# Two weight conversions and one weight load moved from the outer layer's end into the first softmax

**Trace summary.** One profiled execution on the slowest core, in us unless ns is written; L12 is line 12 of the kernel. 1 busy time (PEld: TensorE's weight loads), 2 busy tenths in 40 slices (PEclk: granted clock), 3 DMA queues, 4 the chain that ended last, 5 costly groups with the idle time before them and its releaser, 6 DMA issues.

```text
span 2922.0 us, 44225 instructions; the slowest of 8 cores (2880.7 to 2922.0 us)
## 1 busy us (share of the span) xinstructions
PE 2236.4 (77%) x13582; PEld 1137.1 (39%) x13756; DVE 1354.1 (46%) x2817; ACT 964.0 (33%) x1948; POOL 372.5 (13%) x433
## 2 busy tenths in 40 slices
PE   2268564367877977978878769779888897988988
PEld 1134222133533533534435335235444453534444
DVE  3469464155344345353452543453645536363541
ACT  2223233243333334233332333242333433333320
POOL 0032222000021020010110200101202011020202
PEclk9679777676998989989989879789999999999999
DMA  7979999521462472633616415235234161533423
GB/s 161 197 149 122 147 172 146 101 91 37 129 140 69 153 144 60 198 84 100 170 50 188 114 46 173 91 121 190 84 112 150 62 197 58 158 116 92 154 86 127
DMA packets 125081, 360.85 MB, mean 123 GB/s; under 512 B 20710, under 2 KB 40678, under 8 KB 122616
## 3 DMA queue, kind: packets, MB, share of 16 engines
q1 hardware_dynamic: 100664, 239.41, 27.2%
q0 software_dynamic: 24192, 118.61, 21.0%
HBM read 342.13 MB, written 96.31 MB: 150 GB/s over the span
## 4 chain that ended last, share of the span: by engine, by line
PE 52%; DMA 15%; DVE 10%; issue 8%; ACT 7%; DVEq 5%; SPq 1%; POOL 1%; ACTq 0%; another core or an unknown queue 0%; POOLq 0%
PE pg L1192 23%; PE pg L1205 9%; PE pv L1146 4%; PE pt L1133 3%; PE pa L1161 3%; DMA xT_sp<-xfT 3%; DMA wqkvb<-xs 3%; DVEq L1499 3%; DMA x_sp<-x2r 3%; DMA x2r<-xs 2%; PE pa L1122 2%; PE pa L1096 2%; DVE hT L1560 2%; DMA rs<-mid_sp 2%; DMA xTb<-xT_sp 2%
## 5 line engine op out<-in xcount | busy, mean ns | idle before, releaser
L1192 PE MATMUL pg<-hT,w1r 128*128 128x384 bf16 (+1 forms) x4224 | 697.2, 328 | 15.5 <-ACT gl L1344 8.6
L1192 PEld LDWEIGHTS pg<-hT,w1r 128*128 128x128 bf16 x4224 | 412.0, 98 | 300.2 <-issue 30.3
L1205 PE MATMUL pg<-w2s,ms 128*128 128x512 bf16 (+1 forms) x1567 | 467.9, 405 | 15.6 <-DVE ms L1569 8.8
L1324 ACT ACTIVATE pr<-pa,ng 128x640 bf16<-128x640 f32 (+4 forms) x304 | 229.4, 755 | 622.2 <-DVE ng L1490 600.5
L1569 DVE SCALAR_TENSOR_TENSOR ms<-pg,b1b,gl 128x384 bf16<-128x384 f32 (+1 forms) x264 | 163.3, 618 | 528.9 <-PE pg L1192 517.9
L1344 ACT ACTIVATE gl<-pg,b1b 128x384 bf16<-128x384 f32 (+1 forms) x264 | 153.6, 582 | 524.1 <-PE pg L1192 524.0
L1490 DVE TENSOR_REDUCE ng<-pa 128x1 f32<-128x640 f32 (+4 forms) x304 | 234.4, 771 | 187.4 <-PE pa L1125 184.8
L1096 PE MATMUL pa<-xTb,wqkvb 128*128 128x384 bf16 (+2 forms) x928 | 170.1, 331 | 97.6 <-DMA xTb<-xT_sp 69.4
L955 POOL TENSOR_TENSOR rs<-rs,b2b 128x512 f32<-128x512 f32 (+1 forms) x76 | 96.6, 1273 | 1012.2 <-DMA rs<-mid_sp 1011.3
L1146 PE MATMUL pv<-pT,vring 128*64 128x128 bf16 (+1 forms) x1408 | 148.7, 241 | 90.0 <-DVE pT L1509 81.0
L1146 PEld LDWEIGHTS pv<-pT,vring 128*64 128x64 bf16 x1408 | 98.6, 120 | 222.7 <-issue 220.9
(11 more groups left out here) (137 smaller groups left out, 2433.4 us busy)
## 6 DMA issues: line engine op xcount, KB each, us to landing
w1r<-w1b_sp SPq DMA_DIRECT2D x264, 512.0 KB, 4.3
w1b_sp<-w POOLq DMA_DIRECT2D x14, 1536.0 KB, 19.3
mid_sp<-xin POOLq DMA_DIRECT2D x72, 256.0 KB, 2.6
rs<-mid_sp SPq DMA_DIRECT2D x72, 256.0 KB
wqkvb<-xs SPq DMA_DIRECT2D x32, 512.0 KB, 7.5
x2r<-xs SPq DMA_DIRECT2D x22, 512.0 KB, 17.1
xTb<-xT_sp SPq DMA_DIRECT2D x26, 384.0 KB, 4.8
x_sp<-x2r POOLq DMA_DIRECT2D x18, 512.0 KB, 18.5
```

The costliest lines, as they stand in the source:

```text
L1192: mm = t.matmul(pg[:, 512 * q:512 * q + w], w1r[n % RW1][:, 1024 * q + 128 * c:1024 * q + 128 * c + 128], hT[:, 388 * c + c0:388 * c + c0 ...
L1205: mm = t.matmul(pg[0:X.m, 512 * hf:512 * hf + 512], ms[:, 388 * j + q0:388 * j + q0 + X.m], w2s[:, DIM * j + 512 * hf:DIM * j + 512 * hf + ...
L1324: sc.activation(out=pr[n % 3][0:m, 0:w], in_=ps[0:m, 0:w], func=AF.Exp, bias=ng[0:m, n % 4:n % 4 + 1], accum_out=ng[0:m, 4 + n % 4:5 + n % ...
```

**Starting point.**

- time, median of 2 runs: 3060.39 us (3018.49 to 3102.28)
- profiled execution, its own time: 2923.5 us
- its span, slowest core (2): 2922.0 us
- spans of the 8 cores: 2880.7 to 2922.0 us
- mean granted TensorE clock of core 2: 0.891
- busy: TensorE matmul: 2236.4 us, 77%
- busy: VectorE: 1354.1 us, 46%
- busy: ScalarE: 964.0 us, 33%
- busy: GpSimd: 372.5 us, 13%
- GpSimd's transfer queue q0: 118.61 MB, 21.0% of 16 engines' span
- SyncE's transfer queue q1: 239.41 MB, 27.2%
- chain that ended last: PE 52%, DMA 15%, DVE 10%, issue 8%, ACT 7%

**Computes.**

```
x = x + L0_attn(layernorm(x))              # 16 heads, keys and values from chunk means
y = layernorm(x)
for l in range(2):
    h = shift_token(y)
    q, k, v = split(h @ wqkv[l])           # 8 heads of 64; q and k l2-normed, rotated
    o = local_attention(q, k, v)           # window 512, looks one window back
    y = y + o @ wo[l]
    h = layernorm(shift_token(y)) * lg[l] + lb[l]
    a, g = split(h @ w1[l] + b1[l])        # 1024 x 5460: the first product
    y = y + (a * gelu(g)) @ w2[l] + b2[l]  # 2730 x 1024: the second product
x = x + y
```

**Modification.** In the outer layer's loop the conversions of the first weight come one every fourth tile, six of them, where eight came one every second tile. The other two (numbers 6 and 7) are put behind the middle sum's step (wm) of the first tile, inside the first softmax. The load of the second weight goes from the place behind the first keys and values in the list (GpSimd, which has nothing to do in these, issues it right after the barrier) to behind the second tile's wm. The instructions are the same in kind and number.

```diff
@@ outer_part
             o.put("oe", i=i)
         if 0 <= i - 3 < NWT:
             o.put("ox2", i=i - 3)
-        if i % 2 == 1 and i // 2 < 8:
-            o.put("w1c", l=0, i=i // 2)
+        if i % 4 == 1 and i // 4 < 6:
+            o.put("w1c", l=0, i=i // 4)
     o.put("ph", i=0)
@@ whole_order
         for kind, at in piece:
             o.put(kind, **at)
     o.put("b2ld", l=0)
-    o.put("w2ld", l=0)
     for n in range(RW1):
         o.put("w1l", l=0, i=n)
     part, left = b_part(-1)
     for kind, at in part:
         o.put(kind, **at)
+        if kind == "wm" and at["i"] == 0:
+            o.put("w1c", l=0, i=6)
+            o.put("w1c", l=0, i=7)
+        if kind == "wm" and at["i"] == 1:
+            o.put("w2ld", l=0)
     for f in range(2 * NG):
```

**Predicted.** The prediction took the outer layer to be bound by the transfer engines, and the stretch behind the barrier by waiting on the second weight's load. 13 + 32 - 2 = 43 us gained, 3060 to 3017 us, range 2960 to 3064 us.

**After the run.** New time over old: 0.9835, so faster.

| | before | after |
|---|---|---|
| median of all executions | 2942.01 us (10; 2918.36 to 3102.28) | 2887.38 us (11; 2872.08 to 3006.0) |
| ratio, 95% interval | | 0.9835 (0.979 to 0.9879) |
| span of the profiled execution, slowest core | 2922.0 us | 2872.8 us |
| mean span of the 8 cores | 2901.6 us | 2858.2 us |

The kernel became 1.6% faster, 43 us on the mean of the cores' spans. The median of before, 3060.39 us from two executions, did not hold: eight more of the same kernel took 2918 to 2982 us. Some executions of either kernel show a lower granted clock on four or on eight cores and take up to several per cent longer (the two behind 3060 us belong to them by their length), and every ratio here leaves them out.

A forecast was written before the change was run, and what follows sets the result against it.

The forecast's parts named there:

- the main mechanism: Behind the barrier, 514 to 552 us: the first load of xTb waits through the second weight's load; moving it gains 32 us.
- the range: Whole kernel: 2960 to 3064 us around 3017 us, widened mostly because the two times of before lie 84 us apart.
- the base of the sum: Whole kernel: the starting time of 3060 us, from which the gain of 43 us was taken to reach 3017 us.
- within 2%: Whole kernel: the outcome that the time changes by no more than 2% either way, chance 0.61.
- the 2 us charged to the softmax: First softmax: moved loads stand in the queue ahead of the middle sum's stores, whose buffers residual loads want; 2 us lost.
- 32 us expected: Behind the barrier: xTb's 37.3 us wait on the chain goes, less 5 us for the first group's loads and table.
- 13 us expected: Outer layer, bound by transfer engines: conversions 6 and 7 leave, 2.1 MB at 164 GB/s, 13 us gained.
- Spreading the six: Outer layer: the six remaining conversions move bytes later but remove none, so nothing was given for it.
- The strongest way to the other side: First softmax: stores and residual loads stick behind the 49 us burst, weight tiles come late; about 3079 us, no separate chance.

**Why the main mechanism held and the range did not.**

**The main cause.** The kernel is faster because the load of the second weight no longer runs beside the first small load of activations behind the barrier. With that load alone moved, the stretch from the barrier to the first key matmul fell from 39.4 to 4.3 us and the kernel ran at 0.9851 of its time (0.9771 to 0.9932). With the conversions alone changed, the 39 us stayed as they were and the ratio was 0.9968 (0.9936 to 1.0).

**The step that failed: the base of the sum.** The prediction took 43 us off 3060 us, a median of two executions, and gave 2960 to 3064 us. The table of the kernel before had a profiled execution of 2923.5 us, 137 us under that median. Ten executions of the kernel before have a median of 2942 us and begin at 2918 us. 2923.5 - 43 is 2880 us, and the kernel after measured 2887 us. The gap between the profiled execution and the two times stood there and no step used it; the range was hung around the higher number and missed the result by 73 us at its lower end. The forecast of 1.4% and "within 2%" held at 1.6%. The gain of 43 us came out to the microsecond, but that is in part luck: the load was worth 3 us more than forecast, the conversions 5 us less, and the 2 us charged to the softmax did not come.

**The load behind the barrier: 32 us expected, 35 measured.** The prediction said that the first small load of activations waits through the whole load of the second weight, and took the chain's 37.3 us for it less 5 us for what would replace it. On the mean of the cores the stretch was 39.4 us and became 4.4. On core 2 of the kernel before, 514 to 553 us, the queues show what met there:

```profile
q0 software_dynamic: 288, 5.77, 83.9%
q1 hardware_dynamic: 1584, 0.39, 6.4%
...
w2s<-w POOLq DMA_DIRECT2D x2, 2816.0 KB, 30.0
xTb<-xT_sp SPq DMA_DIRECT2D x2, 128.0 KB, 20.4
rotb<-rot SPq DMA_DIRECT2D x1, 128.0 KB, 37.2
```

And the order of issue, same core (start us, us, engine, line):

```profile
513.61 0.10 POOL L896 MEMSET phc<- 128x1 f32 x1 [7.52 <-DMA xT_sp<-xfT]
513.84 0.93 SPq L807 DMA_DIRECT2D xTb<-xT_sp  x2
514.10 1.13 POOL L912 DMA_DIRECT2D w2s<-w  x2 [0.39 <-issue]
514.82 0.62 SPq L811 DMA_DIRECT2D rotb<-rot  x1
```

From issue to landing, same core, the two halves of xTb (the first group's activations) and then the two transfers of the second weight:

```profile
DMA to landing us min/median/max: 3.6/20.4/37.3
```

```profile
DMA to landing us min/median/max: 23.4/30.0/36.7
```

The activations and their table have 0.39 MB in 1584 packets, the burst of weights 5.77 MB in 288. One half of xTb took 3.6 us and the other 37.3 us; the second transfer of the burst took 36.7 us. What was issued a fraction of a microsecond ahead of the burst got through, and what was issued into it landed at its end. The Trainium skill, DMA: Bandwidth & Descriptors, section "Queues, rings and completion order", says that each transfer engine takes turns between queues, a packet at a time; the rows agree with that so far as 1584 small packets beside 288 large ones need more turns than the burst has. No run here shows single turns, nor that the skill's packets are the ones counted in these rows. When the same burst was held back until the first loads had landed, the second group's load took 32.3 us in place of 3.8, and the stretch from the first keys to the first product took 225.8 us in place of 197.4, so 28 of the 35 us came back: it is the meeting that costs, not the place right behind the barrier.

**The conversions: 13 us expected, 8 measured, from two effects that were missed in opposite directions.** This is the second step that failed. Taking two of eight conversions out of the outer layer was sized by bytes over rate, 2.1 MB at 164 GB/s. On one chip the outer layer took 325 us with eight dense conversions, 306 and 307 us with six dense ones: 18 us, not 13. Spreading the six was given no price, since it removes no bytes. It cost 9 to 11 us: 316 and 318 us with six sparse, so 7 to 9 us remained of the 18. The transfer engines then stood idle early in the layer: 0.70 busy on the mean of the cores from 189 to 266 us in the kernel after, 0.98 before. Over the whole layer they were idle for 29 us with six sparse conversions and for 11 us with six dense. Moving bytes later is not free where the engines have room early and none later. The 13 us took the rate of all traffic in one window, 164 GB/s, for the rate of these conversions. The layer moved 46.4 MB with eight and 44.4 MB with six dense, and the transfer engines worked 314 to 316 us and 295 to 296 us: 2.0 MB stood for about 20 us of their work, some 100 GB/s. Why these conversions hold the engines so long stays open; they landed within 14 us together when they had the engines nearly to themselves.

**The softmax: 2 us charged, 0 measured.** 7.9 MB came into a stretch whose transfer engines were 8% busy. It took 197.6 us from the first key matmul to the first product, against 197.4. SyncE's waits for the stores of the middle sum inside the softmax, before (core 2, from 640 us) and after (core 4, from 600 us); the line, what it waited for, us in total, times, longest:

```profile
SPq L816 <- DMA mid_sp<-xin: 72.9, 3, 29.0
```

```profile
SPq L820 <- DMA mid_sp<-xin: 79.3, 3, 33.7
```

They grew by 6 us in total, and no engine shows it. The strongest way to the other side was that the stores and residual loads stick behind the burst and the weight tiles come late; what there is of it in the rows, 6 us on two different cores, was too small to reach an engine. The conversions had landed by 618 us, 96 us before the first product began (714.0 us on core 4), and the second weight by 670 us, 104 us before the second product (774 us).

**What to carry to other kernels.**

A large load of weights should not be issued where a small load of activations stands at the head of the chain, even when part of the small one is issued a fraction of a microsecond ahead: look for a window whose DMA share is low and whose weights are needed only later, and move the burst there whole. In a stretch bound by transfers, keep the background work dense at its start, while the engines have room; measure both halves of such a change, since one of them may be taking away what the other gives. And begin a sum of microseconds from the execution that the rows come from, not from a median of two that lies over 4% above it.

**What the runs showed of the hardware.**

- Beside 5.8 MB of weights, which took 36.7 us, the later half of the first activations (128 KB) took 37.3 us and their table (128 KB) 37.2 us. Without the weights the same load cost the chain 2.5 us, and the table took 2.8 us.
- The same code of the outer layer took 315 us on the mean of the cores in one run and 325 us in two others, while the stretch from the first keys to the first product took 197.4 to 199.2 us in every run but the one in which the weights' burst met the second group's load. So the stretch with the transfer engines full varied by 3% between runs for the same code, the one with them at most half busy by under 1%.
- Two conversions, 2.0 MB as counted, stood for about 20 us of the transfer engines' work in a stretch that moved 143 to 148 GB/s.
- A conversion of 1536 KB from DRAM to DRAM landed 11.1 us after its issue with the transfer engines nearly free, and in a median of 39.6 us in the outer layer.
